# Attention of a gated cross-attention block: softmax inverses by row sums and transposes instead of denominator matmuls

### Which function is being tuned?

```python
def reference(x, ctx, mask, g_xattn, g_ffn, ...):        # x: 2 x 1024 x 256, ctx: 2 x 64 x 256
    q, k, v = heads(layernorm(x) @ Wq + bq), heads(ctx @ Wk + bk), heads(ctx @ Wv + bv)   # 16 heads of 16
    w = softmax(q k^T / 4 + mask * -1e9)                 # over the 64 context rows
    x = x + tanh(g_xattn) * ((w v) @ Wo + bo)
    h = gelu(qat_lora_linear(layernorm(x), W_fc, ...))   # 8-bit rounded weight plus LoRA of rank 16
    return x + tanh(g_ffn) * qat_lora_linear(h, W_proj, ...)   # 1024 -> 256
```

### Which lines change?

The first chunk (c = 0) stays. In the other three ScalarE takes the exponentials in place, with query rows on partitions, before the transposition, and copies the transposed units out of PSUM. VectorE sums the rows of the exponentials and takes reciprocals; GpSimd spreads each inverse over the 16 columns of its head, TensorE transposes that block (four transposes of 128x128 for half the heads), ScalarE copies it to SBUF, and VectorE multiplies the weighted values by it in one pass. The denominator matmuls, the logarithm and exponential for the inverse, and the Newton step fall away there. The down tiles 0 and 1 come ahead of the transposes in TensorE's stream, tile 2 among them, and tile 3 between the two halves of the heads; three PSUM banks instead of two take the transposed units, and the ring of banks is shifted by one for each chunk.

```diff
+FIRST_SHIFT_BANKS = (5, 6)
+RING = (7, 4, 5, 6)
+
+
+def ring(c):
+    return tuple(RING[(i + c) % 4] for i in range(4))
...
+            proj, inputs, queries = (0, 1), (7, 4), (2, 3)
+        else:
+            r = ring(c - 1)
+            proj, inputs, queries = (2, 3), (r[1], r[3]), (0, 1)
+            order += [(("down", c - 1, t), (r[0], r[1], 1)[t]) for t in range(3)]
+            order += [(("shiftT", c, u), (r[2], r[3], 0)[u % 3]) for u in range(8)]
+            order += [(("den", c, 0), 2), (("o", c, 0), 3), (("den", c, 1), r[2]), (("o", c, 1), 0)]
+            order += [(("down", c - 1, 3), r[0])]
...
+            def spread_inverse(c, m):
+                pool.wait_ge(inverse_ready, nth(c - 1, KD, m))
+                nc.gpsimd.tensor_scalar(inv_rows[:, m].rearrange("p t (h d) -> p t h d", d=DH),
+                                        inv_sum[:, :, m * HH:(m + 1) * HH].unsqueeze(3).broadcast_to([P, T, HH, DH]),
+                                        1.0, 0.0, ALU.mult, ALU.add).then_inc(inverse_spread, 1)
...
+                if c:
+                    spread_inverse(c, 0)
                 if 0 < c < LAST:
                     inverse_deviation(0, slice(0, T), c + 3)
                     mean_offsets(c + 1)
+                if c:
+                    spread_inverse(c, 1)
...
+            def exponentials_by_rows(c, u):
+                act.wait_ge(shifted_ready, nth(c, UNITS, u))
+                nc.scalar.activation(shifted[:, u], shifted[:, u], ACT.Exp).then_inc(probs_ready, 1)
+
+            def probs_out(c, u):
+                key = ("shiftT", c, u)
+                wait_full(act, key)
+                nc.scalar.activation(probsT[:, u // PAIRS, u % PAIRS], bank(key), ACT.Copy).then_inc(freed(key), 1)
+
+            def inverse_out(c, m):
                 key = ("den", c, m)
                 wait_full(act, key)
+                nc.scalar.activation((den_ln, den_guess)[m][:], bank(key), ACT.Copy).then_inc(freed(key), 1)
...
-                exponentials(c, 0)
-                exponentials(c, 1)
-                exponentials(c, 2)
+                exponentials_by_rows(c, 0)
+                exponentials_by_rows(c, 1)
+                exponentials_by_rows(c, 2)
+                copy_t2(c - 1, 0)
+                exponentials_by_rows(c, 3)
+                probs_out(c, 0)
+                probs_out(c, 1)
+                exponentials_by_rows(c, 4)
                 if c == 1:
                     wait_full(act, "bprojT")
                     nc.scalar.activation(bprojT[:], bank("bprojT")[0:LR, 0:D], ACT.Copy).then_inc(freed("bprojT"), 1)
-                copy_t2(c - 1, 0)
-                exponentials(c, 3)
-                exponentials(c, 4)
-                exponentials(c, 5)
+                probs_out(c, 2)
+                exponentials_by_rows(c, 5)
+                t2_high(c - 1, 0)
                 copy_t2(c - 1, 1)
-                guess_inverse(c, 0)
-                t2_high(c - 1, 0)
-                exponentials(c, 6)
-                exponentials(c, 7)
+                probs_out(c, 3)
+                exponentials_by_rows(c, 6)
+                probs_out(c, 4)
+                exponentials_by_rows(c, 7)
+                probs_out(c, 5)
+                inverse_out(c, 0)
                 t2_high(c - 1, 1)
-                guess_inverse(c, 1)
+                probs_out(c, 6)
+                probs_out(c, 7)
+                inverse_out(c, 1)
                 act.preload_act_table(ACT.Gelu)
...
+            def row_sums(c, u):
+                dve.wait_ge(probs_ready, nth(c - 1, UNITS, u))
+                nc.vector.tensor_reduce(row_sum[:, :, 2 * u:2 * u + 2], shifted[:, u], AX_X, ALU.add)\
+                    .then_inc(sums_ready, 1)
+
+            def inverse_sums(c, m):
+                heads = slice(m * HH, (m + 1) * HH)
+                dve.wait_ge(sums_ready, nth(c - 1, UNITS, m * PAIRS + PAIRS - 1))
+                nc.vector.reciprocal(inv_sum[:, :, heads], row_sum[:, :, heads]).then_inc(inverse_ready, 1)
+
+            def normalise(c, m):
+                den, o = ("den", c, m), ("o", c, m)
+                wait_read(dve, den)
+                wait_full(dve, o)
+                nc.vector.tensor_tensor(oT[:, m], bank(o), (den_ln, den_guess)[m][:], ALU.mult).then_inc(freed(o), 1)
...
             def attention_body(c):
                 attention_start(c)
+                for u in range(PAIRS):
+                    row_sums(c, u)
+                inverse_sums(c, 0)
                 dve.wait_ge(x_loaded[c + 1], 16)
                 layernorm_stats(0, c + 1, (0, 1))
                 t2_low(c - 1, 0)
+                row_sums(c, 4)
+                row_sums(c, 5)
+                layernorm_stats(0, c + 1, (2, 3))
+                row_sums(c, 6)
+                layernorm_moments(0, range(T), 2 * c + 3)
+                row_sums(c, 7)
+                inverse_sums(c, 1)
                 normalise(c, 0)
                 gated_ffn(c - 1, 0)
                 t2_low(c - 1, 1)
-                layernorm_stats(0, c + 1, (2, 3))
-                layernorm_moments(0, range(T), 2 * c + 3)
+                gated_ffn(c - 1, 1)
                 normalise(c, 1)
-                gated_ffn(c - 1, 1)
 
...
+            def inverse_rows(c, m):
+                pe.wait_ge(inverse_spread, nth(c - 1, KD, m))
                 key = ("den", c, m)
+                dst = claim(key)
+                for t in range(T):
+                    last = nc.tensor.transpose(dst[:, t * P:(t + 1) * P], inv_rows[:, m, t], ident[:])
+                done(last, key)
...
                 down(c - 1, 0, 0)
                 down(c - 1, 1, 0)
-                transpose_shifted(c, 0)
-                transpose_shifted(c, 1)
                 if c == 1:
                     wait_read(pe, ("wprojT", 1))
                 down(c - 1, 0, 1)
+                down(c - 1, 1, 1)
+                transpose_rows(c, 0)
+                transpose_rows(c, 1)
+                transpose_rows(c, 2)
                 if c == 1:
                     transpose_bproj()
-                transpose_shifted(c, 2)
-                transpose_shifted(c, 3)
-                down(c - 1, 1, 1)
-                transpose_shifted(c, 4)
                 turn_t2(c - 1, 0)
-                transpose_shifted(c, 5)
-                denominators(c, 0)
-                transpose_shifted(c, 6)
+                down(c - 1, 2, 0)
+                transpose_rows(c, 3)
+                transpose_rows(c, 4)
+
+            def attention_body(c):
+                attention_start(c)
+                down(c - 1, 2, 1)
+                transpose_rows(c, 5)
+                turn_t2(c - 1, 1)
                 weighted_values(c, 0)
-                transpose_shifted(c, 7)
+                inverse_rows(c, 0)
+                transpose_rows(c, 6)
                 if c == 1:
                     wait_read(pe, "bprojT")
                 finish_down(c - 1, 0)
-                turn_t2(c - 1, 1)
-
-            def attention_body(c):
-                attention_start(c)
-                denominators(c, 1)
-                weighted_values(c, 1)
+                transpose_rows(c, 7)
                 finish_down(c - 1, 1)
                 for pair in range(2):
                     project(c, 0, pair)
-                down(c - 1, 2, 0)
+                down(c - 1, 3, 0)
+                weighted_values(c, 1)
+                inverse_rows(c, 1)
+                down(c - 1, 3, 1)
                 for pair in range(2):
                     project(c, 1, pair)
+                turn_t2(c - 1, 2)
                 transpose_normed("xT", 0, c + 1, range(T))
-                down(c - 1, 2, 1)
-                down(c - 1, 3, 0)
-                turn_t2(c - 1, 2)
-                down(c - 1, 3, 1)
+                turn_t2(c - 1, 3)
                 finish_down(c - 1, 2)
                 queries(c + 1, 0)
-                turn_t2(c - 1, 3)
 
             def attention_last(c):
                 attention_start(c)
-                denominators(c, 1)
-                weighted_values(c, 1)
+                transpose_rows(c, 5)
+                turn_t2(c - 1, 1)
+                weighted_values(c, 0)
+                inverse_rows(c, 0)
+                transpose_rows(c, 6)
+                finish_down(c - 1, 0)
+                transpose_rows(c, 7)
                 finish_down(c - 1, 1)
                 for pair in range(2):
                     project(c, 0, pair)
-                down(c - 1, 2, 0)
+                weighted_values(c, 1)
+                inverse_rows(c, 1)
+                down(c - 1, 2, 1)
                 for pair in range(2):
                     project(c, 1, pair)
-                down(c - 1, 2, 1)
                 down(c - 1, 3, 0)
                 turn_t2(c - 1, 2)
                 down(c - 1, 3, 1)
```

More of the change, by code:

```diff
@@ L31, in scores, with ups @@
         return [(("scores", c, m, r), r) for r in range(4)]
[L33 to L37, removed]
+    def ups(c, tiles):
```

(94 more changed lines are left out.)

### Where does the old version spend its time?

The page is one execution under the profiler, slowest core; times in us unless marked ns, Lnnn a source line. Parts: engine busy times, 40 slices in busy tenths (PEclk is TensorE's granted clock), DMA queues, the critical chain, the costliest instruction groups (busy, mean ns, idle before and its releaser), DMA issues.

```text
span 188.2 us, 3388 instructions
## 1 busy us (share of the span) xinstructions
PE 174.0 (92%) x1239; PEld 130.3 (69%) x1239; DVE 132.2 (70%) x281; ACT 122.8 (65%) x219; POOL 81.3 (43%) x110
## 2 busy tenths in 40 slices
PE   6899889899969999999999989999999999889991
PEld 5476535657749936977789648867799369666991
DVE  2759999963789749755999287756996387835424
ACT  2372679778999776463798875354997851369631
POOL 3529888579460763265262603390626102600000
PEclk9999999999999999999999999999999999999999
DMA  5899000000500000001000000000000000000003
GB/s 164 238 335 323 12 0 5 2 0 2 201 26 0 0 3 28 28 28 31 0 2 3 0 28 30 2 28 30 3 0 0 0 31 28 30 28 0 3 0 111
DMA packets 10026, 8.38 MB, mean 45 GB/s; under 512 B 3181, under 2 KB 9738, under 8 KB 10010
## 3 DMA queue, kind: packets, MB, share of 16 engines
q1 hardware_dynamic: 9554, 8.03, 13.4%
q10 hardware_dynamic: 456, 0.14, 0.3%
HBM read 6.07 MB, written 2.10 MB: 43 GB/s over the span
## 4 chain that ended last, share of the span: by engine, by line
PE 56%; DVE 23%; ACT 7%; DMA 4%; issue 4%; POOL 2%; SPq 1%; DVEq 0%; POOLq 0%
PE ps L1105 15%; PE ps L1083 8%; PE ps L1087 7%; PE ps L906 5%; DMA wfc_sb<-in_L_ffn_W_fc 4%; PE ps L1033 4%; PE ps L1059 4%; PE ps L1022 3%; PE ps L1096 3%; DVE shifted L698 3%; DVE row_max L704 3%; DVE ps L710 2%; DVE oT L712 2%; PE ps L897 2%; DVE stats L633 2%
## 5 line engine op out<-in xcount | busy, mean ns | idle before, releaser
L320 POOL TENSOR_TENSOR shifted<-shifted,row_max 128x512 f32<-128x512 f32 x32 | 32.8, 1045 | 32.9 <-DVE row_max L704 32.9
L1105 PE MATMUL ps<-wprojT,h_hi 128*128 128x288 f32 x128 | 36.3, 309 | 0.0
L1105 PE MATMUL ps<-wprojT,h_lo 128*128 128x288 f32 x128 | 34.6, 295 | 0.0
L744 DVE TENSOR_TENSOR h_lo<-ps,h_hi 128x512 fp32r<-128x512 f32 x32 | 22.1, 691 | 8.6 <-ACT h_hi L519 8.6
L514 ACT ACTIVATE ps<-ps,bias_cols,wscale 128x512 f32<-128x512 f32 x32 | 23.9, 747 | 5.2 <-PE ps L1096 5.2
L435 ACT ACTIVATE probsT<-ps 128x512 f32<-128x512 f32 x32 | 18.3, 597 | 9.3 <-PE ps L1033 9.1
L1105 PEld LDWEIGHTS ps<-wprojT,h_hi 128*128 128x128 f32 x128 | 24.1, 188 | 0.3
L1105 PEld LDWEIGHTS ps<-wprojT,h_lo 128*128 128x128 f32 x128 | 24.1, 188 | 0.3
L1083 PE MATMUL ps<-x2T_hi,wfcT 128*128 128x512 f32 x64 | 21.1, 420 | 0.7 <-DVE h_lo L744 0.6
L698 DVE TENSOR_TENSOR shifted<-ps,mask_neg 128x512 f32<-128x512 f32 x32 | 20.6, 682 | 0.1
L704 DVE TENSOR_REDUCE row_max<-shifted 128x8 f32<-128x512 f32 x32 | 20.4, 676 | 0.0
(11 more groups left out here) (142 smaller groups left out, 322.1 us busy)
## 6 DMA issues: line engine op xcount, KB each, us to landing
wfc_sb<-in_L_ffn_W_fc SPq DMA_DIRECT2D x2, 512.0 KB, 7.6
wproj_sb<-in_L_ffn_W_proj SPq DMA_DIRECT2D x1, 1024.0 KB, 8.3
wproj_sb<-in_x SPq DMA_DIRECT2D x2, 512.0 KB, 5.0
out<-x_front SPq DMA_DIRECT2D x8, 128.0 KB, 1.7
out<-wproj_sb SPq DMA_DIRECT2D x8, 128.0 KB, 1.7
x_front<-in_x SPq DMA_DIRECT2D x2, 256.0 KB, 3.5
x_front<-in_x SPq DMA_DIRECT2D x1, 512.0 KB, 6.6
wk_sb<-in_L_xattn_Wk SPq DMA_DIRECT2D x1, 256.0 KB, 6.5
```

The lines of the kernel that those rows point to most:

```text
L320: nc.gpsimd.tensor_tensor(scores, scores, row_max[:, u].unsqueeze(2).broadcast_to([P, HH, KC]), ALU.subtract)\
L744: nc.vector.tensor_tensor(h_lo[:, f], bank(key), h_hi[:, f].bitcast(F32), ALU.subtract)\
L1105: last = nc.tensor.matmul(dst[:, 0:DOWN], h[:, f, t * P:(t + 1) * P], wprojT[:, f], start=(f == 0 and n == 0), stop=(f == FC - 1 and n == ...
```

### How fast was the old version?

| | |
|---|---|
| time, median of three runs | 188.98 us (188.95 to 191.12) |
| the profiled execution: its own time, its span | 189.93 us, 188.2 us |
| busy over the span: TensorE, VectorE, ScalarE, GpSimd | 174.0, 132.2, 122.8, 81.3 us |
| TensorE's granted clock, share of full speed | 0.999 |
| from the start of the down projection in the second chunk to the same place in the third (57.50 to 97.60 us) | 40.10 us: TensorE busy 39.44, VectorE 29.78, ScalarE 27.56, GpSimd 18.75 |
| attention of the third chunk with the down projection (98.59 to 125.85 us) | 27.26 us: TensorE busy 26.50, VectorE 19.65, ScalarE 18.07, GpSimd 10.84 |

### What was predicted before the run?

TensorE was taken as nearly saturated, busy 39.4 of 40.1 us per chunk. Losses of 2.9 us in chunks 2 and 3 each and 2.4 us in the last, shaded for stalls, gave 195.0 us, range 187.0 to 199.5.

### What happened to the run time?

Run time went up by 6.0%.

The changed kernel takes 200.89 us (median of four runs, 200.04 to 202.22) against 189.19 us before in the same comparison: a ratio of 1.060, 95% interval 1.051 to 1.070. It is slower.

A forecast was written before the change was run, and what follows sets the result against it.

The forecast's parts named there:

- The saving on TensorE: Attention of the three changed chunks: transposes replacing denominator passes save TensorE about 1.2 us per chunk, 3.6 us in all.
- The LoRA low part behind the row sums: VectorE's new order: second LoRA low part done at 113.2 us against 111.8 before; TensorE idles over 2 us.
- The table load behind the inverse copy: ScalarE stands at the copy, so its table load (1.28 us) and the normalisation (2.08 us) come after it.
- Little work left to cover the layernorm chain: End of each changed chunk's attention: little TensorE work remains to cover that chain, none in the last; no separate size.
- The sum: Loss over the three changed chunks: 2.9 us in each of chunks 2 and 3, 2.4 us in the last.
- The way to the other side: Queues run far enough ahead that TensorE never waits and keeps its 3.6 us: 185.4 us; faster by over 2%: chance 0.08.

### Why the prediction had the direction and the cause right, and the size too small

The prediction was 195.0 us, within 187.0 to 199.5; the kernel takes 200.89 us, ratio 1.060 (1.051 to 1.070).

**The main cause.** The change makes TensorE wait. In the attention of the third chunk it stood 5.2 us at four places (2.62, 0.35, 0.92 and 1.32 us), where the kernel before was busy 26.50 of 27.26 us; the 0.4 us that each exchange of denominators for transposes saves is small beside that. Most of it comes from the order of the queues: with the changed kernel's instructions all kept, and only three of its orders altered (the first half's product and the LoRA low part ahead of the last row sum on VectorE, the table load and the normalisation ahead of the inverse copy on ScalarE, down tile 3 back behind the second half's values on TensorE, its second half behind the second projection too), it takes 193.70 us. That is 7.2 of the 11.7 us lost, across two sets of runs; as a ratio to before, 1.060 falls to 1.018 (1.012 to 1.025). What stays goes with waits that are left, 2.75 us in that chunk; whether they are of order or of the added work no run shows, and in no order that was tried was the kernel faster than before.

**The saving on TensorE**, forecast as 1.2 us per chunk, was sized too large: by busy time 2.13 us of denominator matmuls went in the third chunk and 1.31 us of transposes came, 0.8 us. The forecast set the denominators with their tail (1.07 us) against the transposes without theirs (0.44 us). Either way the waits outweigh it.

**The LoRA low part behind the row sums.** The prediction counted from the end of the row maxima: 4.9 us of sums and 4.1 us of other VectorE work, 9.0 us until the low part is done. It took 8.9 us (107.03 to 115.96), and TensorE's wait, forecast as over 2 us, was 2.62. With that low part and the product ahead of it moved up on VectorE alone the wait fell to 0.98 us and the kernel to 197.91 us. With the row sums cut to almost nothing, and the order left, it fell to 1.23 us, no further: the product ahead of the low part then waits for ScalarE's copy. So the work ahead of the low part costs TensorE that time by its place: with part of it moved behind the low part the wait fell further than with nearly all of the sums gone.

**The table load behind the inverse copy** was named rightly and was worth less than a reader of the trace would give it. ScalarE stood 8.27 us at that copy, but in that time TensorE was itself on its way to what is copied, through its 2.62 us wait and the projection at half clock. With the load and the normalisation put ahead of the copy TensorE's 0.92 us wait went, but the next one, 1.32 us, was still there, and the time didn't improve (202.39 us).

**Little work left to cover the layernorm chain.** With the second half's values and inverses ahead of down tile 3, and half of that tile behind the second projection, the wait of 1.32 us went and the third chunk was 1.6 us shorter in the trace; the time of the whole kernel, 195.74 to 200.45 us, doesn't settle what that is worth.

**Where the size failed.** The sum was 8.2 us: 2.9 us in the second and third chunk each and 2.4 us in the last. The traces show +3.57, +5.42 and +2.15 us, 11.1 us. Three steps went wrong.

- The sum was shaded by 2.2 us, from 197.2 to 195.0 us, for stalls put in series that might overlap. No row stood behind that, and the stalls were in series.
- The clock was put at nothing: every TensorE row was taken at full clock. In the third chunk the granted clock fell to 0.50 for 3.1 us right behind the 2.62 us wait, the first projection took 3.16 instead of 1.73 us, and with the down half that cost 1.66 us.
- The stalls themselves were counted 1.3 us too short (11.1 less 1.7 us, against 8.2). In the third chunk the second projection was to end 3.5 us later than before (120.7 instead of 117.2 us); counted from the start of the down projection it ended 5.95 us later, 4.3 us without the clock's part.

Added to 195.0 us these make 200.2 us, where the profiled run took 200.29 us; so close a fit is luck, since the profiled run of the kernel before was 0.95 us slower than the base of the forecast, and the first of the stretches began 0.76 us earlier after the change. The other runs carry more of the clock: the four runs of the changed kernel show mean granted clocks of 0.991, 0.978, 0.991 and 0.982 at 200.29, 202.22, 200.04 and 201.50 us, and what is missing to 1.000, taken of spans near 200 us, is 1.8 to 4.4 us (an estimate, which charges every such stretch in full; for the profiled run it gives 1.8 us, and the rows 1.66). Not all of that is the change's: runs of the kernel before show 0.987 to 1.000. Filling the longest wait with idle transposes kept the clock up there, but a stretch at half clock came 12 us later behind another wait, and the time stayed at 201.82 us. With the row sums cut to almost nothing, one run had a clock of 1.000 and took 196.10 us, the other three, at 0.977 to 0.983, 199.77 to 200.43 us; that is one run, and what makes the clock fall in one run and not in another stays open.

**The way to the other side**, that the queues run far enough ahead for TensorE never to wait (185.4 us), didn't happen: for that one low part TensorE waited 1.93, 2.62 and 1.52 us in the three chunks.

### What carries over to other kernels?

When an engine that is 97% busy (26.50 of 27.26 us) is relieved of a microsecond by giving other engines more, walk the receiving queues in program order up to the first thing that the busy engine needs: here the place of the work ahead of a 0.3 us LoRA step cost more than the work itself, since other orders alone brought the ratio from 1.060 to 1.018. They didn't bring a gain: a microsecond off the busy engine, of which 0.8 us came, pays only if no new wait is left. Work that looks movable may be the cover of a chain; before it is pulled forward, ask what will then stand behind the next projection. And price a new wait on TensorE above its own length, since a stretch at half clock may follow it (1.66 us behind a wait of 2.62 us).

### What did the runs show of the hardware?

- Behind a wait of 2.62 us, with transposes and one small matmul ahead of it, the granted clock was 0.50 for 3.1 us (116.6 to 119.7 us). A wait of 1.93 us in the second chunk of the same profile was followed by full clock (a projection of 1.73 us). With 22 identity transposes in place of the longer wait the clock stayed at 1.00 there, and fell 12 us later, behind waits of 0.92 and 1.32 us with transposes between them. The Trainium skill, page "TensorE: Matmul & The Clock Gate", Part 1, says that the clock has two levels and goes by how busy TensorE has recently been; the rows agree with the two levels, 0.50 and 1.00.
- The load of ScalarE's table costs 1.29 us from its start to the start of the next instruction (123.16 to 124.45 us). The Trainium skill, page "ScalarE: Activation LUTs", section "What ACT_TABLE_LOAD costs", adds a drain to the load and gives about 2.66 us in all; here no such drain shows beside the load (the copy before it ends at 123.14 us), and the measurement decides.
- GpSimd spreads 32 inverses over 512 columns in 0.62 us, less than the 1.05 us of its subtraction on a tile of the same size.
